# Second attention's logits in three fp16 products instead of one fp32 product

### What does this kernel compute?

```python
def _L1_attn_ref(x, qkv_w, qkv_b, out_w, out_b, decay_alpha):
    ...
    qkv = x @ qkv_w.T + qkv_b
    qkv = qkv.reshape(B, T, 3, NHEAD, HEAD_DIM).transpose(2, 0, 3, 1, 4)
    q, k, v = (qkv[0], qkv[1], qkv[2])
    logits = jnp.einsum('bhqd,bhkd->bhqk', q, k) / SCALE
    pos = jnp.arange(T, dtype=jnp.float32)
    dist = jnp.abs(pos[None, :] - pos[:, None])
    alpha = jax.nn.softplus(decay_alpha)
    logits = logits - alpha[:, None, None] * dist[None]
    attn = jax.nn.softmax(logits, axis=-1)
    out = jnp.einsum('bhqk,bhkd->bhqd', attn, v)
    out = out.transpose(0, 2, 1, 3).reshape(B, T, D)
    out = out @ out_w.T + out_b
    return out
```

### What does the change do?

Q and the masked K are held as two fp16 parts, a high part (rounded) and a low part (the rest), in the room that the fp32 values took. Each logits product becomes high x high, high x low and low x high. ScalarE writes the high parts of k and q from PSUM, VectorE writes the low parts (two operations each), and GpSimd masks both parts, four operations a batch in place of two, against an fp16 head mask spread out once at the start. For the first batch VectorE does the masking, before and after. The factor -1/4 of q moves from ScalarE's operation into the query weights, scaled once on GpSimd ahead of their split. TensorE waits for the low parts before it writes their PSUM banks anew.

```diff
@@ -224,8 +224,8 @@
         used[0] = 0
         pT = [carve(NT, HH, T) for i in range(2)]
         ring = [carve(3, T) for i in range(4)]
-        q1 = [carve(KC, T) for i in range(2)]
-        ksb1 = carve(KC, T)
+        q1 = [carve(KC * T).bitcast(f16).rearrange("p (k c t) -> p k c t", k=2, c=KC) for i in range(2)]
+        ksb1 = carve(KC * T).bitcast(f16).rearrange("p (k c t) -> p k c t", k=2, c=KC)
         rbs = carve(KC, T)
         rspread = carve(NT, D)
         hid = [carve(FFC, GN)]
...
@@ -235,7 +235,7 @@
         shid.append(tiles[:, 2 * NT * TOPK * D:2 * NT * TOPK * D + FC * GN].rearrange("p (j n) -> p j n", j=FC))
         shid.append(late[:, FC * GN:2 * FC * GN].rearrange("p (j n) -> p j n", j=FC))
         ednf = edn[:, :, :].rearrange("p j n -> p (j n)")
-        kb = [ednf[:, i * KC * HH * T:(i + 1) * KC * HH * T].rearrange("p (c h t) -> p c h t", c=KC, h=HH) for i in range(2)]
+        kb = [ednf[:, i * KC * HH * T:(i + 1) * KC * HH * T].bitcast(f16).rearrange("p (k c h t) -> p k c h t", k=2, c=KC, h=HH) for i in range(2)]
         hid.append(ednf[:, 0:FFC * GN].rearrange("p (j n) -> p j n", j=FFC))
 
         fade = [spare[i][0:TT, :].rearrange("p (h t) -> p h t", h=HEADS) for i in range(2)]
...
@@ -255,6 +255,7 @@
         wqp, wkp, wvp = [w[:, :, :].rearrange("p c n -> p (c n)").bitcast(f16).rearrange("p (c n k) -> p c n k", c=KC, k=2) for w in (wq, wk, wv)]
         xnTp = xnT[:, :, :].rearrange("p c t -> p (c t)").bitcast(f16).rearrange("p (k c t) -> p k c t", k=2, c=KC)
         b2c = sb("b2c", [P, KC])
+        heads = sb("heads", [P, HH, T], f16)
 
         xpart = [tiles[:, (2 + i) * KC * GN:(3 + i) * KC * GN].bitcast(f16).rearrange("p (k c n) -> p k c n", k=2, c=KC) for i in range(2)]
 
...
@@ -764,12 +765,14 @@
             def logits1(b, p, u):
                 half, t, n, w = UNITS1[u]
                 if u == 0:
-                    pe.wait_ge(s_q1, 2 * b + 2)
+                    pe.wait_ge(s_q1p, b + 1)
                 if u % (NU1 // 2) == 0:
-                    pe.wait_ge(s_kb, 2 * b + half + 1)
+                    pe.wait_ge(s_kb, 4 * b + 2 * half + 2)
                 since(pe, s_min, NU1 * b + u - 1)
-                mm(bank[4 + u % 2][0:TT, 0:w * T], q1[p][:, half, t * TT:(t + 1) * TT], kb[p][:, half, n:n + w, :],
-                   start=True, stop=True).then_inc(s_sps, 1)
+                for i, (kw, kx) in enumerate(PRODUCTS):
+                    last = mm(bank[4 + u % 2][0:TT, 0:w * T], q1[p][:, kw, half, t * TT:(t + 1) * TT], kb[p][:, kx, half, n:n + w, :],
+                              start=(i == 0), stop=(i == 2))
+                last.then_inc(s_sps, 1)
 
             def turn_probs(b, u):
                 half, t, n, w = UNITS1[u]
...
@@ -783,6 +786,7 @@
 
             def turn4(b):
                 pe.wait_ge(s_x2, B + b + 1)
+                pe.wait_ge(s_k1p, min(b + 3, B) if isinstance(b, int) else b + 3)
                 since(pe, s_lg, B + b)
                 for t in range(NT):
                     for c in range(KC):
...
@@ -812,9 +816,10 @@
                                       skip_group_check=True, tile_position=(0, 32 * i))
                 last.then_inc(s_pv1, 1)
 
-            def sums1(b):
+            def sums1(b, final=False):
 
                 pe.wait_ge(s_rspread, b + 1)
+                pe.wait_ge(s_q1p, b + 1 if final else b + 2)
                 for half in range(KC):
                     for t in range(NT):
                         last = mm(bank[2][:, half * T + t * TT:half * T + (t + 1) * TT],
...
@@ -906,7 +911,7 @@
             turn_probs(B - 1, NU1 - 1)
             turn4(B - 2)
             mix1(B - 1, 1, 1)
-            sums1(B - 1)
+            sums1(B - 1, final=True)
             router(B - 2)
             pe.wait_ge(s_min, NU1 * B)
             ff_up(1)
...
@@ -1207,9 +1212,9 @@
 
             def keys1(b):
                 act.wait_ge(s_k1ps, b + 1)
-                since(act, s_kb, 2 * b)
+                since(act, s_kb, 4 * b)
                 for o in range(KC):
-                    ins = acte(ksb1[:, o, :], bank[0][:, o * T:(o + 1) * T], ACT.Identity, bias=qkb[:, 1, o:o + 1])
+                    ins = acte(ksb1[:, 0, o, :], bank[0][:, o * T:(o + 1) * T], ACT.Identity, bias=qkb[:, 1, o:o + 1])
                 ins.then_inc(s_k1, 1)
 
             def queries1(b, p):
...
@@ -1217,8 +1222,7 @@
                 since(act, s_sps, NU1 * (b - 1))
                 for o in range(KC):
 
-                    acte(q1[p][:, o, :], bank[2][:, o * T:(o + 1) * T], ACT.Identity, bias=nqb[:, o:o + 1],
-                         scale=-1.0 / SCALE).then_inc(s_q1, 1)
+                    acte(q1[p][:, 0, o, :], bank[2][:, o * T:(o + 1) * T], ACT.Identity, bias=nqb[:, o:o + 1]).then_inc(s_q1, 1)
 
             def probs(b, p, u):
                 half, t, n, w = UNITS1[u]
...
@@ -1699,6 +1703,20 @@
                 dve.wait_ge(s_lgps, B + b + 1)
                 v.tensor_scalar(lg[:, bass.ds(b * (NT * NE), NT * NE)], bank[0][0:TT, 0:NT * NE], 1.0, None, ALU.mult).then_inc(s_lg, 1)
 
+            def keys_low(b):
+                dve.wait_ge(s_k1, b + 1)
+                for o in range(KC):
+                    ins = v.scalar_tensor_tensor(ksb1[:, 1, o, :], bank[0][:, o * T:(o + 1) * T], qkb[:, 1, o:o + 1],
+                                                 ksb1[:, 0, o, :], ALU.add, ALU.subtract)
+                ins.then_inc(s_k1p, 1)
+
+            def queries_low(b, p):
+                dve.wait_ge(s_q1, 2 * b + 2)
+                for o in range(KC):
+                    ins = v.scalar_tensor_tensor(q1[p][:, 1, o, :], bank[2][:, o * T:(o + 1) * T], nqb[:, o:o + 1],
+                                                 q1[p][:, 0, o, :], ALU.add, ALU.subtract)
+                ins.then_inc(s_q1p, 1)
+
             def turned1(b):
 
                 dve.wait_ge(s_xT1, b + 1)
...
@@ -1750,6 +1768,10 @@
                             normed(b + 1, nch, s_xn1, mv, rstd, xn)
                         elif u == 5:
                             turned1(b + 1)
+                        elif u == 7:
+                            keys_low(b + 1)
+                        elif u == 10:
+                            queries_low(b + 1, 1 - p)
                     if not first:
                         if u == 2:
                             sums1(b - 1, 1 - p)
...
@@ -1783,10 +1805,15 @@
             shared_add(2)
             turned1(0)
 
-            dve.wait_ge(s_k1, 1)
+            keys_low(0)
+            dve.wait_ge(s_heads, 1)
+            dve.wait_ge(s_k1p, 1)
             for half in range(KC):
-                v.tensor_tensor(kb[0][:, half, :, :], ksb1[:, half:half + 1, :].to_broadcast([P, HH, T]),
-                                hmask[:, :].unsqueeze(2).to_broadcast([P, HH, T]), ALU.mult).then_inc(s_kb, 1)
+                for k in range(2):
+                    v.tensor_tensor(kb[0][:, k, half, :, :], ksb1[:, k, half:half + 1, :].to_broadcast([P, HH, T]),
+                                    heads[:, :, :], ALU.mult).then_inc(s_kb, 1)
+                if half == 0:
+                    queries_low(0, 0)
             values1(0, 0)
             step1(0, 0, first=True)
             step1(1, 1, second=True)
...
@@ -1865,6 +1892,7 @@
                 for par in range(2):
                     g.memset(vz[i][par][:, :, :, :, :], 0.0).then_inc(gch, 1)
             pool.wait_ge(s_mask, 48)
+            g.tensor_copy(heads[:, :, :], hmask[:, :].unsqueeze(2).to_broadcast([P, HH, T])).then_inc(s_heads, 1)
 
             def keys(b, p):
                 c = Chain(pool, gch, 8 + 6 * b + min(max(b - 1, 0), NDOWN))
...
@@ -1932,6 +1960,8 @@
 
                 i, part = divmod(n, 3)
                 w, parts = ((wq, wqp), (wk, wkp), (wv, wvp))[i]
+                if n == 0:
+                    c(g.tensor_scalar(w[:, :, :], w[:, :, :], -1.0 / SCALE, None, ALU.mult))
                 tmp = wtmp[:, 0:KC * D].rearrange("p (c n) -> p c n", c=KC)
                 if part == 0:
                     c(g.tensor_copy(tmp, w[:, :, :]))
...
@@ -2000,11 +2030,12 @@
                 p = b % 2
                 if b + 1 < B:
                     combine(b + 1)
-                pool.wait_ge(s_k1, b + 1)
+                pool.wait_ge(s_k1p, b + 1)
                 since(pool, s_sps, NU1 * (b - 1))
                 for half in range(KC if b else 0):
-                    g.tensor_tensor(kb[p][:, half, :, :], ksb1[:, half:half + 1, :].to_broadcast([P, HH, T]),
-                                    hmask[:, :].unsqueeze(2).to_broadcast([P, HH, T]), ALU.mult).then_inc(s_kb, 1)
+                    for k in range(2):
+                        g.tensor_tensor(kb[p][:, k, half, :, :], ksb1[:, k, half:half + 1, :].to_broadcast([P, HH, T]),
+                                        heads[:, :, :], ALU.mult).then_inc(s_kb, 1)
                 hb = h[:, b * NT * D:(b + 1) * NT * D].rearrange("p (t d) -> p t d", t=NT)
                 pool.wait_ge(s_xn1, b + 1)
```

(4 more changed lines are left out.)

### Where does the old version spend its time?

How to read it: one execution, slowest core, us unless ns; L and a number is a source line. 1 busy time by engine, 2 the same in 40 slices (tenths; PEclk the granted TensorE clock), 3 DMA queues, 4 the chain that set the end, 5 groups by cost and what they waited for, 6 DMA issues and landing times.

```text
span 641.3 us, 13957 instructions
## 1 busy us (share of the span) xinstructions
PE 559.3 (87%) x4512; PEld 393.0 (61%) x4513; DVE 402.2 (63%) x1227; ACT 321.2 (50%) x975; POOL 279.3 (44%) x249
## 2 busy tenths in 40 slices
PE   6697877889867858999999789999989999987997
PEld 4475655667645535677776556666657667665775
DVE  1368668776447764544542675787886877757853
ACT  2554533565123243333331248878778878737630
POOL 4367347443000429972423786766675526001100
PEclk9789878999779779999999899999999999989999
DMA  7550000000083041222311000010010000000002
GB/s 225 151 212 26 3 22 21 0 21 24 25 333 155 18 154 50 82 80 75 65 41 61 16 25 26 2 38 26 12 37 13 23 10 0 13 13 11 1 23 64
DMA packets 20528, 35.21 MB, mean 55 GB/s; under 512 B 4166, under 2 KB 14904, under 8 KB 19630
## 3 DMA queue, kind: packets, MB, share of 16 engines
q1 hardware_dynamic: 14764, 19.40, 9.3%
q0 software_dynamic: 2880, 6.82, 4.1%
q10 hardware_dynamic: 2836, 8.37, 3.7%
HBM read 25.41 MB, written 6.36 MB: 50 GB/s over the span
## 4 chain that ended last, share of the span: by engine, by line
PE 60%; DVE 19%; issue 6%; ACT 4%; DMA 2%; POOL 1%; DVEq 1%; ACTq 0%; SPq 0%; POOLq 0%
PE pair L771 7%; PE pair L660 5%; PE pair L931 4%; PE pair L491 4%; PE bank L677 4%; PE bank L780 3%; ACT eup L1230 2%; PE pair L605 2%; PE bank L516 2%; PE pair L830 2%; DVE eup L1682 2%; PE bank L615 2%; PE pair L809 2%; DVE eup L1584 2%; PE bank L504 2%
## 5 line engine op out<-in xcount | busy, mean ns | idle before, releaser
L1230 ACT ACTIVATE eup<-eup,mn 82x164 f32<-82x164 f32 x256 | 107.7, 422 | 47.5 <-DVE mn L1682 46.9
L1682 DVE CUSTOM_DVE_ANT_0 eup<-pair,qb 82x164 f32<-82x164 f32 x256 | 70.4, 319 | 32.0 <-PE pair L771 30.9
L771 PE MATMUL pair<-edn,eup 128*82 128x492 f32 (+1 forms) x192 | 87.5, 538 | 0.8 <-DVE h L1579 0.8
L780 PEld LDWEIGHTS bank<-ident,eup 82*82 82x82 f32 x512 | 44.0, 120 | 52.6 <-issue 35.0
L780 PE MATMUL bank<-ident,eup 82*82 82x82 f32 x512 | 52.8, 236 | 4.3 <-ACT eup L1230 2.9
L2006 POOL TENSOR_TENSOR edn<-eup,hmask 128x1312 f32<-128x1312 f32 x14 | 33.0, 2375 | 48.5 <-ACT eup L1212 48.5
L1876 POOL TENSOR_TENSOR eup<-eup 128x82 f32<-128x82 f32 (+3 forms) x32 | 18.1, 593 | 73.1 <-DVE eup L1369 73.1
L1230 ACT ACTIVATION_READ_ACCUMULATOR eup<-eup,mn 82x1 f32 x256 | 48.1, 188 | 0.0
L491 PE MATMUL pair<-qb,eup 64*82 64x164 f32 x384 | 43.5, 341 | 4.5 <-ACT eup L1049 4.0
L660 PE MATMUL pair<-eup,tiles 128*128 x252 | 46.5, 331 | 0.5 <-issue 0.5
L1911 POOL DMA_INDIRECT tiles<-rows_in,owner x14 | 15.0, 1073 | 69.0 <-DVE slot L1570 55.1
(11 more groups left out here) (277 smaller groups left out, 1308.8 us busy)
## 6 DMA issues: line engine op xcount, KB each, us to landing
eup<-in_eup ACTq DMA_DIRECT2D x4, 1536.0 KB, 11.7
routed_out<-tiles SPq DMA_DIRECT2D x28, 128.0 KB, 1.7
x2T<-x2Ts SPq DMA_DIRECT2D x15, 164.0 KB, 2.3
eup<-in_w SPq DMA_DIRECT2D x2, 1024.0 KB, 5.8
eup<-in_edn SPq DMA_DIRECT2D x2, 768.0 KB, 9.8
tiles<-in_edn SPq DMA_DIRECT2D x2, 768.0 KB, 14.3
rows_in<-x2s SPq DMA_DIRECT2D x8, 160.0 KB
out<-h SPq DMA_DIRECT2D x8, 160.0 KB
```

What stands on the lines that cost most here:

```text
L771: mm(bank[4 + u % 2][0:TT, 0:w * T], q1[p][:, half, t * TT:(t + 1) * TT], kb[p][:, half, n:n + w, :], start=True, stop=True).then_inc(s_sp ...
L780: last = nc.tensor.transpose(bank[6 + u % 2][0:TT, (kt * w + i) * TT:(kt * w + i + 1) * TT], ring[u % 4][0:TT, i, kt * TT:(kt + 1) * TT], ...
L1230: ins = acte(ring[u % 4][0:TT, i, :], ring[u % 4][0:TT, i, :], ACT.Exp, scale=-1.0, bias=mn[:, col:col + 1], accum_out=rsum[p][:, col:col ...
L1682: ins = v.tensor_tensor_reduce(out=ring[u % 4][0:TT, i, :], in0=bank[4 + u % 2][0:TT, i * T:(i + 1) * T], in1=fade[t][:, half * HH + n + i ...
```

### How long did it take before?

| | before |
|---|---|
| median of three runs | 645.43 us |
| profiled execution, its own time | 643.15 us |
| its span in the profile | 641.3 us |
| mean granted TensorE clock | 0.943 |
| busy over the span: TensorE, VectorE, ScalarE, GpSimd | 87%, 63%, 50%, 44% |
| first and last start of a logits product | 370.0 and 564.0 us |
| starts of the keys' product on the chain that ended last | 433.22, 457.85, 483.85, 508.59 us |

### Faster or slower?

New time over old: 1.0231, so slower.

| | before | after |
|---|---|---|
| median | 642.70 us | 657.24 us |
| lowest, highest | 636.86, 648.14 us | 652.67, 658.88 us |
| profiled execution, its own time | 643.15 us | 652.67 us |
| its span in the profile | 641.3 us | 650.7 us |
| mean granted TensorE clock | 0.943 | 0.929 |

The change makes the kernel slower: the ratio is 1.0231, with a 95% interval of 1.0177 to 1.0285. The profiled execution after the change is the quickest of its four, so its trace shows 9.4 us more span and not the median's whole loss.

A forecast was written before the change was run, and what follows sets the result against it. The prediction took TensorE to bound the second attention, at about 25 us a batch. From 645.4 us it took 11 us of TensorE saving and added 2 us at the start: 636 us, between 628 and 645.

The forecast's parts named there:

- TensorE would save 14 us, and 11 would remain: Second attention's logits: three fp16 products for one fp32 save about 14 us over eight batches, 11 kept as TensorE waits more.
- One unit: Second attention's logits on TensorE: 492 columns take about 0.65 us as three fp16 products, against 0.82 in fp32.
- VectorE's four added subtractions: Second attention, each batch: four subtractions of 164 columns cost VectorE about 1.2 us, taking it from 19.5 to 20.7 us.
- 2 us at the start: Ahead of the first logits: scaled query weights and the first batch's keys, masked in two parts on VectorE, add about 2 us.
- A fp16 mask would take 2.4 to 2.9 us: GpSimd's masking of K: four operations a batch in place of two, 9.5 or 11.4 us instead of 4.8.
- The forecast's way to a slower kernel: GpSimd's fp16 masks at 4 us, batch 27 us, five or six batches wait: about 661 us; slower by over 2%: 0.08.
- The masks would use up GpSimd's slack: Second attention: GpSimd's masking rises from 4.8 to 9.5 or 11.4 us, nearly using up a wait of 7.5 a batch.
- floor near 23 us a batch: Second attention: with GpSimd's slack nearly used up, a batch of about 25 us can't go far below 23 us.
- GpSimd's wait as 7.5 us a batch: Second attention before the change: GpSimd waits 45.3 us in six batches, taken as its slack for added masks.

### Why was the prediction wrong?

The main cause is that GpSimd's masking of K went from two operations a batch to four back to back, 10 us long, and that two VectorE operations of each batch's norm then stood still beside them. Leaving out the two added masks brought the kernel from a ratio of 1.0231 to 0.9889 of the time before, a difference of 22 us, with VectorE's subtractions, the waits and as many products on TensorE still in place. Rewriting only the two VectorE operations that were held, with GpSimd's work unchanged, brought 10.4 us of it back (1.0231 to 1.0069, give or take 4 us). After that GpSimd's own loop (masks, bias, gathers, combine) set the pace for two batches.

Point by point:

- **TensorE would save 14 us, and 11 would remain: right**, as far as one run's interval of 7 to 14 us goes. Three fp16 products in place of one fp32 product, without any of the low parts' extra work, took 633.8 us against 644.8, a ratio of 0.9839 or 10.4 us less. One unit took 0.63 us for 0.82, where the forecast had 0.65.
- **VectorE's four added subtractions and 2 us at the start would be all that these cost: right.** The subtractions took 0.38 us each, 1.5 us a batch for the 1.2 estimated; the first logits product started 1.8 us later; with all that and the new waits in place, but with half of the masks, the kernel was at 637.4 us, some 3 us above the products alone, about as much as the two runs are uncertain.
- **A fp16 mask would take 2.4 to 2.9 us: right**, 2.54 us. The forecast's way to a slower kernel was a mask of 4 us. That didn't happen; its 661 us lay near the 657 measured by luck. Its 27 us for such a batch don't come out of its own figures either: 25 us less 7.5 of wait and with 11.2 more of masks is 28.7.
- **The masks would use up GpSimd's slack and so cost nothing but a floor near 23 us a batch: this step failed.** The prediction added up each engine's busy time as if VectorE and GpSimd were independent, so the hold stood in its sum at nothing. In the trace after the change the two VectorE operations of a layer norm (82x256, fp32, from SBUF to SBUF) meet the masks. One that starts at 419.63 us ends at 425.17, right behind the masks' end at 425.02; the second one of a batch takes 2.60 us in five of eight batches. Before, they took 0.40 us, as the masks were over when they came. From 400 to 533 us the two have 12.6 us of the chain that ended last, and GpSimd has no piece of it. The time before already held the sign: the same kind of operation, for the next batch's norm, took 1.43 us in several batches and 0.40 in another, the long ones beside GpSimd's combine of the routed outputs.
- **TensorE's clock fell behind the holds: not in the sum.** After working 1.72 of 7 us it was granted 0.50, the 1.2 GHz level, for the 6 us that followed, where the stage before ran at 1.00 throughout from 380 to 560 us. Over 400 to 560 us the changed kernel was granted 0.94. This is read from the traces; no run prices the clock apart from the wait.
- **The floor near 23 us a batch was sized too low.** It took GpSimd's wait as 7.5 us a batch, the mean of 45.3 us over six waits. One of the six, in the batch without gathers, is 17.59 us; the other five are 4.2 to 6.9, 5.6 on average, against 5.3 us of masking added.

```profile
460.78 4.71 POOL L2006 TENSOR_TENSOR edn<-eup,hmask 128x1312 f32<-128x1312 f32 x2 [5.55 <-ACT eup L1212]
...
535.07 4.71 POOL L2006 TENSOR_TENSOR edn<-eup,hmask 128x1312 f32<-128x1312 f32 x2 [17.59 <-ACT eup L1212]
```

With the norm rewritten so that it wasn't held, GpSimd's masks started every 24.1 to 25.2 us with nothing else to wait for but its gathers: 10.05 us of masks, 1.3 of bias, 4.7 for four gathers, 1.8 until the rows came, 6.2 for the combine. The kernel before took about 25 us a batch, so TensorE's saving found next to nothing to gain in the batches with gathers. With the masks cut in pieces, 11.4 us of them, the interval grew to 25.7 to 26.1 us and the kernel was at 651.5 us.

- **The two don't simply add.** In the changed kernel, in the batches with gathers, two sets of masks followed on the last at 24.3 and 24.5 us without waiting, and three at 26.3 to 28.3 us, after waits of 2 to 4 us for VectorE. So the hold set the time there, and the loop stands behind it: with the norm rewritten, the chain that ended last ran through GpSimd's work and gathers alone from 395.6 to 450.0 us, and no piece behind that, up to 540 us, was GpSimd's. So the loop accounts for part of the 11 us that the rewritten norm didn't bring back. How much isn't shown; no run shortened GpSimd's loop while the masks stayed as long.

The Trainium skill, SBUF - State Buffer, section Who interferes with whom, states this as a rule: VectorE and GpSimd share one pair of SBUF ports, which whoever issues first locks for its whole instruction, and `tensor_scalar` and `copy` can take it, but not the `tensor_scalar` form that also writes out its accumulator. The traces agree on which operations are held: the plain form took 2.60 us in most batches, about one mask of 2.54, the copy 3.13 us on average once the masks were moved onto it, and the form with an accumulator 0.47 us in the middle of the masks. On the length the measurement goes beyond the one instruction, and it decides: one hold of the plain form, 5.54 us, lasted through the two masks behind the one it met, and four of the copies took 3.9 to 4.7 us, through the rest of one mask and the next.

Moving the masks out of the norm's way, in itself right, made the kernel slower still (670.5 us, ratio 1.0389): the norm took 0.41 us again, but the masks then held the copy of the softmax's reciprocals for 3.13 us in place of 0.44, and the granted clock from 400 to 560 us was 0.86. The time held was no longer than the norm's had been, 16 us from 400 to 560 us, so the further loss isn't explained by it alone; the lower clock may be part, which no run shows apart. GpSimd waited 4 to 7 us for VectorE in each batch there, so its loop wasn't the pace. And doubling the masks in the kernel before cost only 0.3%, within its uncertainty: there the held operations took 1.4 us, and no clock was lost. So in that kernel, whose GpSimd loop stayed just inside the time of a batch, the added masking as such cost almost nothing. What differs in the slower kernels is how long a hold lasts and where it falls, and, once the hold is gone, the loop.

### To carry to other kernels

Before work is added to GpSimd, look in the timeline for what VectorE does while it would run: here an fp32 subtract-and-scale and a copy from SBUF to SBUF were held, at the longest until a whole run of GpSimd instructions had ended (0.4 us became 5.54). The profile books the hold as busy time of the held operation, so look for one form with several durations. Then add up GpSimd's own loop with its DMA waits against the time of a batch that is aimed at, not the one of today, and read the wait batch by batch, as one long one can make the mean (7.5 us where five of the six averaged 5.6). Moving the work aside only helps if no such operation stands at the new place. Writing the held operation in a form that isn't held, here the one with an accumulator, brought back 10.4 us.

### What did the runs show of the hardware?

- A hold can outlast the GpSimd instruction it started under. The operation that started at 419.63 us, in the second of four masks of 2.5 us, ran through until the fourth had ended, 5.54 us, and four copies that met two masks back to back took 3.9 to 4.7 us. With a wait for the mask before between masks of 2.38 us, no operation of the norm into x2s took over 2.08 us.
- GpSimd gained nothing from fp16 in this multiply: 1,312 elements took 2.54 us in fp16 and 2.38 us in fp32. The fp16 masks read the head mask in full, the fp32 ones spread one value per head, so the type isn't the only difference.
- VectorE's `tensor_scalar` of 256 elements took 0.47 us with an accumulator and 0.40 us without. As it then did one arithmetic step and not two, the norm needed four operations for two: 1.8 us a batch in place of 0.74.
